# A routed expert layer behind a convolution block: image 3's tokens, the token banks and the second one-hots in another order

## What was changed

Half of image 3's tokens (its third and fourth group of two tiles) move behind the first one-hot matmuls on PE, and their evacuation on ACT behind the first rows of ones. Tokens rotate through four PSUM banks and not three, and the ranks and first one-hots go to other banks. For the first two groups the input's product is formed ahead, and the residual's product is added in PSUM, so that they don't wait for DVE's sum. On ACT `turned` 0 stands ahead of the normalising of images 2 and 3, which is spread over the steps 0 to 2; on PE the second ranks stand behind `hidden` 1 and no longer ahead of `hidden` 0. The second rows of ones and one-hots move a step later.

```diff
-        Y3_AGAIN = 0
-        TOKEN_BANK = (5, 2, 3)
+        Y3_AGAIN = 2
+        TOKEN_BANK = (5, 4, 0, 1)
+        AHEAD = 2
...
-        ONES_AT = {2: (0,), 3: (1, 2, 3)}
-        ONE_HOTS_AT = {3: (0,)}
-        ONE_HOTS_EARLY_AT = {4: (1, 2, 3)}
+        ONES_AT = {3: (0, 1), 4: (2, 3)}
+        ONE_HOTS_EARLY_AT = {4: (0, 1)}
+        ONE_HOTS_AT = {4: (2, 3)}
...
             relu3(2, 1)
+            token_scale(0)
+            token_norm(0)
+            evacuate_tokens(2, range(2))
             relu3(3, 1)
-            evacuate_tokens(2, range(2))
-            for b in range(B // 2):
-                token_scale(b)
-                token_norm(b)
-                evacuate_tokens(2, range(2 + b, 3 + b))
-            evacuate_tokens(3)
+            token_scale(1)
+            evacuate_tokens(2, range(2, 3))
+            token_norm(1)
             for m in range(2):
                 rows_of_ones(m + 1, OHQ_A, m)
+            evacuate_tokens(2, range(3, PT // 2))
+            evacuate_tokens(3)
...
-            token_norm(2)
             turned(0)
-            token_norm(3)
+            token_norm(2, range(PT // 2))
             for j in range(NJ):
+                if j == 0:
+                    for k in range(turned_by(-1), turned_by(0)):
+                        turned(k)
                 gelu(j)
+                if j < 3:
+                    token_norm(2 + (j + 1) // 2, range((j + 1) % 2 * PT // 2, ((j + 1) % 2 + 1) * PT // 2))
...
-                for k in range(turned_by(j - 1), turned_by(j)):
+                for k in range(turned_by(j - 1), turned_by(j) if j else 1):
...
-            for b in range(2):
-                for h in range(2):
-                    s = slice(b * HW + h * HALF, b * HW + (h + 1) * HALF)
-                    dve.wait_ge(r3_done, 2 * b + h + 1)
-                    nc.vector.tensor_tensor(X[:, s], X[:, s], R3[:, b, h * HALF:(h + 1) * HALF], ALU.add).then_inc(x1_done[b], 1)
+            for b, h in ((0, 1), (1, 0), (1, 1), (0, 0)):
+                s = slice(b * HW + h * HALF, b * HW + (h + 1) * HALF)
+                dve.wait_ge(r3_done, 2 * b + h + 1)
+                if (b, h) == (0, 0):
+                    dve.wait_ge(tok_done, AHEAD)
+                nc.vector.tensor_tensor(X[:, s], X[:, s], R3[:, b, h * HALF:(h + 1) * HALF], ALU.add).then_inc(x1_done[b], 1)
...
+            def token_bank(g, i):
+
+                return PS[:, TOKEN_BANK[g % 4], i * (C + E):(i + 1) * (C + E)]
+
+            def tokens_of_input(g, stop):
+
+                for i in range(2):
+                    last = nc.tensor.matmul(token_bank(g, i), X[:, (2 * g + i) * P:(2 * g + i + 1) * P], RG[:, :],
+                                            start=(stop or i == 0), stop=stop)
+                return last
+
             def tokens(b, groups=range(PT // 2)):
...
+                    if g >= 4:
+                        pe.wait_ge(tokc_done, g - 3)
+                    if g >= AHEAD:
+                        last = tokens_of_input(g, summed)
+                    if not summed:
+                        for i in range(2):
+                            t = (2 * g + i) % PT
+                            last = nc.tensor.matmul(token_bank(g, i), R3[:, b, t * P:(t + 1) * P], RG[:, :],
+                                                    start=False, stop=(i == 1))
...
-            keep_busy(6, 5)
+            keep_busy(4, 5)
+            tokens_of_input(0, False)
+            pe.wait_ge(gn3v_done, 1)
+            tokens_of_input(1, False)
...
             tokens(2, range(3))
-            pe.wait_ge(r3_done, 2 * B)
             first_ranks()
             tokens(2, range(3, PT // 2))
-            tokens(3)
+            tokens(3, range(2))
...
-                one_hot(i + 1, OHQ_A, i, 2 * i, bank(4, 2 * QA), i == 0, i == 1)
-            keep_busy(12, 7)
+                one_hot(i + 1, OHQ_A, i, 2 * i, bank(7, 2 * QA), i == 0, i == 1)
+            tokens(3, range(2, PT // 2))
+            keep_busy(6, 6)
...
+            pe.wait_ge(tokc_done, B * PT // 2)
             turn_in(0)
...
-                if j == 0:
-                    ranks()
                 if j < NJ:
                     hidden(j)
+                if j == 1:
+                    ranks()
```

## What the kernel has to compute

```python
def reference(x, ...):                      # x: (4, 128, 32, 32) f32
    x = x + conv_block(layernorm_over_channels(x))   # 1x1, four dilated dynamic filters, 1x1, 1x1, group norms
    t = tokens(x)                           # 4096 tokens of 128
    u = layernorm(t)
    logits = u @ gate_w.T                   # 8 experts
    vals, idx = top_k(logits, 2); w = softmax(vals)
    for e in range(8):
        h = gelu(u @ w1[e].T + b1[e])       # 128 -> 512
        y = h @ w2[e].T + b2[e]             # 512 -> 128
        t = t + comb[:, e] * y              # comb: w at idx, 0 elsewhere
    return from_tokens(t)
```

## Where the time went without the edit

| what | before |
|---|---|
| median of the runs | 344.94 us |
| the profiled execution's own time, and its span | 341.56 us, 339.8 us |
| PE busy / GpSimd busy | 286.7 us (84%) / 202.0 us (59%) |
| chain that ended last, by engine | PE 65%, DVE 18%, ACT 6% |
| first gather on GpSimd | 142.37 us |
| PE busy, 144 to 151 us, and 178 to 308 us | 1.83 of 7.00 us, 130.00 of 130.00 us |
| GpSimd's waits for DVE's copies, 165 to 318 us | 5.1 us |
| table load on ACT | 146.04 us, 1.28 us long |

### One profiled run, no edit

One profiled execution on the slowest core, in us unless ns is written; L12 is line 12 of the kernel. 1 busy time (PEld: TensorE's weight loads), 2 busy tenths in 40 slices (PEclk: granted clock), 3 DMA queues, 4 the chain that ended last, 5 costly groups with the idle time before them and its releaser, 6 DMA issues.

```text
span 339.8 us, 4697 instructions
## 1 busy us (share of the span) xinstructions
PE 286.7 (84%) x1475; PEld 201.5 (59%) x1475; DVE 181.8 (53%) x431; ACT 148.7 (44%) x352; POOL 202.0 (59%) x193
## 2 busy tenths in 40 slices
PE   2999999987897695837999999999999999993054
PEld 0245535342333374526998888888888888882032
DVE  3673699999995789579936111211121222312096
ACT  2742221120103578186845555545554543342182
POOL 9300269697980021277847777777777777775271
PEclk9999989896999798569999999999999999998555
DMA  7100000000000004465525656656665656531585
GB/s 296 71 3 0 0 2 0 0 2 0 0 0 4 0 0 177 139 190 220 162 93 170 185 170 207 202 178 182 205 207 179 180 182 220 181 118 39 214 356 187
DMA packets 13767, 41.79 MB, mean 123 GB/s; under 512 B 3120, under 2 KB 3120, under 8 KB 13744
## 3 DMA queue, kind: packets, MB, share of 16 engines
q1 hardware_dynamic: 8640, 29.52, 25.9%
q0 software_dynamic: 4096, 8.40, 7.7%
q10 hardware_dynamic: 1008, 3.59, 2.7%
HBM read 32.05 MB, written 9.44 MB: 122 GB/s over the span
## 4 chain that ended last, share of the span: by engine, by line
PE 65%; DVE 18%; ACT 6%; POOL 4%; issue 3%; DMA 2%; DVEq 0%; POOLq 0%; SPq 0%; ACTq 0%
PE PS L1398 20%; PE PS L1409 20%; PE PS L1262 5%; DVE PRF L860 5%; PE PS L1248 3%; PE PS L1209 3%; POOL RX L465 2%; DVE PRF L1164 2%; PE PS L1365 2%; PE PS L1387 2%; PE PS L1326 2%; PE PS L1420 2%; ACT SCR L658 2%; DMA SCR<-expert_rows 1%; PE PS L1273 1%
## 5 line engine op out<-in xcount | busy, mean ns | idle before, releaser
L693 ACT ACTIVATE MV<-PS,WE 128x256 f32<-128x256 f32 x156 | 61.2, 475 | 57.2 <-PE PS L1398 57.2
L517 POOL DMA_INDIRECT expert_rows<-RX,dsti x64 | 62.7, 980 | 21.9 <-issue 16.8
L1398 PE MATMUL PS<-SCR,WE 128*128 (+1 forms) x312 | 75.2, 384 | 0.0
L1409 PE MATMUL PS<-MV,WE 128*128 128x256 f32 x312 | 73.8, 379 | 0.0
L472 POOL TENSOR_TENSOR PRF<-PRF 128x1024 f32<-128x1024 f32 x21 | 49.5, 2360 | 39.2 <-DVE PRF L860 37.3
L1409 PEld LDWEIGHTS PS<-MV,WE 128*128 128x128 f32 x312 | 58.8, 190 | 7.9
L1398 PEld LDWEIGHTS PS<-SCR,WE 128*128 128x128 f32 x312 | 57.2, 193 | 6.8 <-issue 0.2
L510 POOL DMA_INDIRECT RX<-token_rows,dsti x46 | 45.2, 983 | 17.2 <-issue 17.2
L1124 DVE TENSOR_SCALAR PRF<-PS,WE 128x256 f32 x30 | 14.5, 484 | 71.3 <-PE PS L1409 71.3
L860 DVE TENSOR_TENSOR PRF<-RX,PS 128x512 f32<-128x512 f32 x66 | 41.6, 675 | 4.4 <-PE PS L1248 4.3
L1248 PE MATMUL PS<-FT,k 72*128 72x512 f16 x72 | 27.9, 409 | 4.5 <-DVE PRF L860 3.1
(11 more groups left out here) (245 smaller groups left out, 384.6 us busy)
## 6 DMA issues: line engine op xcount, KB each, us to landing
WE<-experts SPq DMA_DIRECT2D x39, 514.5 KB, 3.6
token_rows<-SCR SPq DMA_DIRECT2D x4, 512.0 KB, 4.1
SCR<-expert_rows SPq DMA_DIRECT2D x4, 512.0 KB, 7.9
SCR<-expert_rows ACTq DMA_DIRECT2D x4, 512.0 KB, 8.2
out<-PRF SPq DMA_DIRECT2D x8, 256.0 KB, 2.2
X<-x ACTq DMA_DIRECT2D x2, 512.0 KB, 6.4
X<-x SPq DMA_DIRECT2D x2, 512.0 KB, 8.2
first_token_rows<-SCR SPq DMA_DIRECT2D x2, 512.0 KB, 2.6
```

The source lines that it names most:

```text
L517: nc.gpsimd.indirect_dma_start(yr, bass.IndirectOffsetOnAxis(ap=dsti[:, 1, q:q + 1].bitcast(U32), axis=0), YS[:, q % NR, :], None).then_in ...
L693: last = nc.scalar.activation(GF[:, j % 2, c * STEP:(c + 1) * STEP], first_layer(j, c), ACT.Gelu, bias=part(j, "b1")[:, c:c + 1])
L1398: last = nc.tensor.matmul(first_layer(j, c), part(j, "w1")[:, c * P:(c + 1) * P], columns, start=True, stop=True)
L1409: last = nc.tensor.matmul(second_layer(j), part(j, "w2")[:, c * C:(c + 1) * C], GF[:, j % 2, c * STEP:(c + 1) * STEP], start=(c == 0), sto ...
```

## Measured

Change in run time: +1.1%.

| | before | changed |
|---|---|---|
| median of ten runs (lowest to highest) | 345.24 us (341.43 to 347.9) | 347.14 us (345.48 to 352.63) |
| ratio to before, 95% interval | | 1.0113 (1.0064 to 1.0162) |
| profiled execution, its span | 341.56 us, 339.8 us | 348.62 us, 346.8 us |
| PE busy | 84% | 84% |

What follows compares the result with a forecast made beforehand. Not bandwidth but a routing chain over PE, DVE and ACT, then PE's dense steps, set the end. Gains of 3 us (gathers) and 6 (hidden layer 0), partly given back, left step 5 about 4 earlier: 340.8 us, range 337.8 to 344.2.

Steps and rivals of the forecast that it cites:

- Gathers about 3 us earlier: Before the expert steps: with ACT's evacuation behind the rows of ones, PE's one-hot matmuls end near 137.6 instead of 140.7 us.
- Hidden layer 0 up by some 6 us: Step 0's first layer, at 151.19 us before, starts some 6 us earlier, with second mask and eight normalisings put behind it.
- DVE's last one-hot product stays near 168.4: Second routing on DVE: it still starts near 151 us, so its last one-hot product stays near 168.4; part given back.
- The one-hots end near 173, step 5 starts about 4 us earlier: Steps 4 and 5 on PE: one-hots end near 173 instead of 175.5 us; without output 3 ahead, step 5 gains about 4.
- GpSimd's 5.1 us of waiting in the loop lets the gain through to the end: Expert loop from step 5: GpSimd's 5.1 us of waiting lets step 5's earlier start, about 4 us, reach the end.
- The strongest way to slower: Steps 2 to 4: late stores and expert loads collide, PE stalls several us at low clock, step 5 starts 2 us later.

## Looking back

### Why the prediction was wrong

**Main cause.** The forecast was 340.8 us, the measured median 347.14. The change gained 5 us at the first expert step and lost more than that between the steps 3 and 5, by two reorderings that were part of the same change. One: the second one-hots were moved a step later and so split around step 3's second layer; with this alone put back the kernel took 343.01 us instead of 347.14, and the second list of rows came 5.2 us earlier. Two: the normalisings spread over steps 0 to 2 delayed image 3's store, behind which the load of expert 4 stood in the same queue; with the load put ahead of that store and nothing else changed, the kernel took 343.25 us. With both mended (and the second ranks a step earlier) it took 340.32 us, 0.990 of the kernel before, close to the forecast. By the runs the two losses are of one size, about 4 us each alone; by the profiles the split is the larger (the end 5.1 us against 2.6). They overlap in part: together they are worth 6.8 us in the runs and 7.2 in the profiles. Putting the one-hots back also lets one of them run while PE waits for expert 4 (2.93 us of waiting became 1.29); but where that wait was already gone, the one-hots and the ranks together still brought the end 4.6 us forward in the profiles, 2.9 us in the median.

Times "after the norm", below, count from the end of the third group norm's last small operation, at 115.05 us in the profile before and 118.53 in the changed one.

**"Gathers about 3 us earlier": right.** The first gather starts 24.40 us after the third norm instead of 27.32, because the rows of ones no longer stand behind the evacuation of image 3's last tokens.

**"Hidden layer 0 up by some 6 us": right in kind, 1 us too much.** It is 5.0 us. A part of the rest can be read in the changed kernel's profile, though no run takes it apart. The half of image 3's tokens behind the one-hots ran on PE from 141.05 to about 145.0 us after 4.5 us of waiting, at a granted clock of 0.50 (the lower level, 1.2 GHz): 1.1 us for four matmuls where four took 0.63 us at 1.00 some 13 us before. So ACT's last evacuation began at 145.06, DVE's statistics waited 0.85 us for it and the table load followed later.

**"DVE's last one-hot product stays near 168.4": wrong, but without effect in the changed kernel.** It moved 2.5 us back (53.33 to 55.88 after the norm), since the ranks now wait for step 1's first layer, which itself waits for gathers. With the ranks put a step earlier the product came 5.1 us earlier and the kernel took 347.73 us, no better. An idle time of 4.94 us on DVE looked like the cause and was not: the product was not what PE waited for. In the two runs in which expert 4 came early and the ranks stayed late, PE did wait for it, but only 0.26 and 0.50 us.

**"The one-hots end near 173, step 5 starts about 4 us earlier": the step that failed.** Counted from the norm the forecast put the list at 58 us and step 5 at 58.6 (173 and 173.7 less the 115.05 of its trace); they came at 64.2 and 64.1. (Its own figures don't quite give 173 either: 175.5 less 1.38 is 174.1, and nothing is named for the last microsecond.) The forecast said that PE would wait in step 4 for expert 4's weights and for the rows of ones, but it carried neither wait through to its size.

The load of expert 4 was given no time of its own. In the kernel before it started at 161.22 us, 46.2 after the norm, as soon as step 0's finish released its buffer, and PE did not wait for it. With the change that finish came 2.1 us earlier, but the load now stood behind the store, and so behind the last four normalisings, which stood behind GELUs: it started at 166.22 us, 47.7 after the norm, and took 5.22 us to land. Step 3 was over before it landed, so PE waited 2.93 us.

The rows of ones behind step 3's result were priced as one-hot matmuls alone (1.38 us). What stands between the first pair of one-hots and the second is step 3's second layer (1.77 us), its finish on ACT (0.47), a copy (0.28) and a row of ones (0.80): from 176.24 to 179.64, 3.4 us, in which PE idles 1.42. This delays the list by all of it, and PE by the idle time. ACT could have written these rows while it stood idle for 2.89 us ahead of the finish, but they come behind it in its list: ACT's rows of ones start right behind that finish and copy, although DVE had written what they read by 170.8 and 172.8 us. The Trainium skill states it of this engine too ("Perfetto Trace Analysis", section "Tensor Engine Instruction (MATMUL, LD_WEIGHTS)"): "ACT/DVE/GPSIMD are strict FIFO". The trace agrees, for ACT, with the times just given.

**"GpSimd's 5.1 us of waiting in the loop lets the gain through to the end": borne out only where the list of rows came as early.** With the one-hots back, the ranks early and expert 4's load ahead of the store, the list came 3.6 us earlier than in the kernel before, step 5 too, and the end 3.6 us earlier: there everything got through. But the forecast had the list only 2.5 us earlier and step 5 about 4, and nothing in the profiles shows that the sum of GpSimd's waits is slack for the difference. From DVE's copy of the second list to the end of the last second layer it is 132.4 to 133.0 us in the profiles of the kernels before and after and of all six variants, whichever stage was late. Where the one-hots stand together, step 5 starts 1.9 us behind that copy and PE needs 130.8 us from there without a gap. In the changed kernel the list no longer comes ahead of step 5, and from step 5 the loop takes 132.5 us. The chain of what ended last leaves PE there for GpSimd's gathers and scatters at 225 us. This is that chain in the changed kernel (start us, us, what):

```profile
224.75 0.23 PE PS L1411 x2
...
225.19 0.83 POOL RX L511
...
253.20 4.21 DMA expert_rows<-RX,dsti
...
257.53 0.09 DVE RX L1142
...
259.04 4.72 DMA WE<-experts
...
264.23 1.77 PE PS L1422 x7
```

From 225 to 253 us GpSimd has nothing but the 0.3 us between its issues and one such wait for PE; a late scatter holds up DVE's copy of outputs, that holds up a finish, that the next load of weights, and PE's step waits 0.74 us for it (and 0.30 at 225). So the last second layer was 1.7 us later than step 5's own delay accounts for. In three runs the one-hots were still split and a like amount was lost, but more of it in another way, by step 5's first layer at a low clock: 2.1 us with the load ahead of the store (that layer took 3.23 us instead of 1.89), 1.5 with the ranks a step earlier (3.38) and 1.5 with the normalisings in one piece (2.81). The last of these has a chain over GpSimd too, from 233 us on; in the one with the early ranks PE doesn't wait in the loop at all. So this link rests on two chains, and no run isolates it.

**"The strongest way to slower", 347 us:** it was put as collisions of late stores and expert loads that stall PE in steps 2 to 4. This is half of what happened; the other half, the split one-hots, was on the side of the gains in the sum.

### What to carry to other kernels

Work that is pulled ahead gains only as far as the next join: follow every input of the first step that is to start earlier (here weights, rows of ones and the list of rows of step 4) through its own engine's list, with times, and not only the input that was last before. Moving work later on one engine also moves what stands behind it in that list and in the queues that wait for it: a spread normalising delayed a store, and the store a load of weights. And an idle engine in front of the slow stretch is not proof: take the wait away and look whether anything follows.

### What the runs showed of the hardware

The convolution stage, which the change doesn't touch, ran at a mean granted clock of 0.95 of 2.4 GHz in one execution and 0.75 in another (80 to 104 us), and the third norm ended 3.5 us apart; how much of that the clock made, no run shows. This is as large as the effect that was measured, so stages were compared from the norm on. Behind nearly equal waits PE's clock differed as well: step 0's first layer took 3.41 us in the changed kernel (granted 0.60 from 149 to 153 us) and 1.97 with expert 4's load ahead of the store (1.00 from 146 to 149), though PE's list ahead of it is the same and it had waited 2.2 and 2.1 us for its input; step 5's took, in the same two profiles, 1.89 and 3.23 us (1.00 and 0.67) behind the same wait of 1.42 us ahead of the last one-hots.
